# Attention and mixture of experts on one core: one activation table set, and scatter addresses read from eight row buffers

## The edit

A row load now waits for the normalisation of the tile four before and for the landing of the scatter eight before. POOL's residual add stands ahead of the scatter in a step. The step number is counted modulo 8 in place of 4, and the transposed hidden tile uses the front's nT buffers.

```diff
--- before.py
+++ after.py
@@ -30,6 +30,7 @@
 MOE_TILES = T * TOPK // P + E - 1
 TOKEN_TILES = T // P
 RES = D // 2
+LN_EXP_TABLES = 6
 
 GROUPS = [[0]] + [[b, b + 1] for b in range(1, B - 1, 2)] + [[B - 1]]
 GROUP_OF = {b: g for g, bs in enumerate(GROUPS) for b in bs}
@@ -80,6 +81,7 @@
 NWR = 4
 NR = 4
 NV = 3
+XR = 8
 
 
 def block_kernel(nc, x, xt, par, con, dst, weights, out):
@@ -191,17 +193,15 @@
         w_hi = sb("w_hi", [P, 2, NW], F32R)
         w_lo = sb("w_lo", [P, 2, NW], F32R)
         wd = sb("wd", [P, NW])
-        xrow = ring("xrow", [P, ROW], n=RING)
+        xrow = ring("xrow", [P, ROW], n=XR)
         tn = ring("tn", [P, D])
         t32 = ring("t32", [P, P])
         t_hi = ring("t_hi", [P, P], F32R)
         t_lo = ring("t_lo", [P, P], F32R)
         sg = [a[:, :, :].rearrange("p t k -> p (t k)") for a in prob]
         hid = [a[:, :, :].rearrange("p t k -> p (t k)") for a in probT]
-        hidT = ring("hidT", [P, INTER])
+        hidT = nT
         warm = sb("warm", [P, 1])
-        zero_i = sb("zero_i", [P, 1], I32)
-        idx = ring("idx", [P, 1], I32, n=RING)
         ysb = ring("ysb", [P, D], n=RING)
 
         yin = [a[:, :, :].rearrange("p j n -> p (j n)").rearrange("p (t k d) -> p t k d", t=NT, k=TOPK) for a in w_raw]
@@ -257,7 +257,6 @@
                  "cnt_done dn_done dnt_done eidx_done past_done "
                  "ereg_done row_done plan_done warm_done fill_ready fill_done odd_filled whi_done wlo_done "
                  "tn_done xr_ps t32_done thi_done tlo_done g_ps u_ps sg_done hid_done hT_ps hT_sb y_ps ysb_done "
-                 "zero_ready idx_done "
                  "z0_done z_done st3_done mv3_done var3_done rs3_done shift3_done o_done").split()
         sm = {n: sem(n) for n in names}
 
@@ -282,12 +281,12 @@
             first = -(-(depth + RING) // RING) * RING
             turns = (n_items - first) // UNROLL
             for s in range(first):
-                step(s, s % RING, lambda lag, s=s: 0 <= s - lag < n_items)
+                step(s, s % UNROLL, lambda lag, s=s: 0 <= s - lag < n_items)
             with eng.Fori(0, turns) as i:
                 for r in range(UNROLL):
-                    step(i * UNROLL + (first + r), r % RING, lambda lag: True)
+                    step(i * UNROLL + (first + r), (first + r) % UNROLL, lambda lag: True)
             for s in range(first + UNROLL * turns, n_items + depth):
-                step(s, s % RING, lambda lag, s=s: 0 <= s - lag < n_items)
+                step(s, s % UNROLL, lambda lag, s=s: 0 <= s - lag < n_items)
 
         def far(i, n):
 
@@ -365,11 +364,13 @@
 
             def load_rows(s, r, live):
                 if live(0):
+                    r4 = r % RING
+                    at = sp.value_load(rowoff[0:1, bass.ds(s, 1)], min_val=0, max_val=X_ROWS - P)
                     if far(s, RING):
-                        sp.wait_ge(sm["hid_done"], s - (RING - 1))
-                        sp.wait_ge(sm["idx_done"], s - (RING - 1))
-                    at = sp.value_load(rowoff[0:1, bass.ds(s, 1)], min_val=0, max_val=X_ROWS - P)
-                    sp.dma_start(xrow[r][:, :], expert_rows[bass.ds(at, P), :]).then_inc(xr_in[r], 16)
+                        sp.wait_ge(sm["tn_done"], s - (RING - 1))
+                    if far(s, XR):
+                        sp.wait_ge(y_sent[r4], turn(s - XR, r4))
+                    sp.dma_start(xrow[r][:, :], expert_rows[bass.ds(at, P), :]).then_inc(xr_in[r4], 16)
 
             looped_steps(sp, load_rows, MOE_TILES, 0)
 
@@ -571,6 +572,8 @@
             A = nc.scalar.activation
             col = lambda c: params[:, c:c + 1]
             flat = lambda a: a[:, :, :].rearrange("p t d -> p (t d)")
+            nc.scalar.add_instruction(mybir.InstLoadActFuncSet(name=nc.get_next_instruction_name(),
+                                                               act_func_set_id=LN_EXP_TABLES))
             act.wait_ge(sm["para_in"], 16)
             nc.scalar.mul(bq_s[:, :], col(BQ), QSCALE).then_inc(sm["bq_ready"], 1)
             act.wait_ge(sm["bq_ready"], 1)
@@ -967,7 +970,7 @@
 
             def experts(s, r, live):
                 if live(0):
-                    dve.wait_ge(xr_in[r], turn(s, r))
+                    dve.wait_ge(xr_in[r % RING], turn(s, r % RING))
                     if far(s, 2):
                         dve.wait_ge(sm["xr_ps"], s - 1)
                     V.tensor_scalar(tn[r % 2][:, :], xrow[r][:, 0:D], xrow[r][:, C_MEAN:C_MEAN + 1],
@@ -982,7 +985,7 @@
                     V.tensor_tensor(t_lo[i2][:, :], t32[i2][:, :], t_hi[i2][:, :].bitcast(F32), ALU.subtract
                                     ).then_inc(sm["tlo_done"], 1)
                 if live(2):
-                    i, i2, r2 = s - 2, r % 2, (r - 2) % RING
+                    i, i2, r2 = s - 2, r % 2, (r - 2) % XR
                     dve.wait_ge(sm["sg_done"], i + 1)
                     dve.wait_ge(sm["u_ps"], i + 1)
                     if far(i, 2):
@@ -1029,8 +1032,6 @@
         @block.gpsimd
         def _(pool):
             G = nc.gpsimd
-            G.memset(zero_i[:, :], 0).then_inc(sm["zero_ready"], 1)
-            pool.wait_ge(sm["zero_ready"], 1)
             pool.wait_ge(sm["half_ready"], 1)
             pool.wait_ge(sm["dest_ready"], 1)
 
@@ -1054,25 +1055,18 @@
 
             def experts(s, r, live):
                 if live(4):
-                    pool.wait_ge(sm["idx_done"], s - 3)
+                    r4 = r % RING
                     pool.wait_ge(sm["ysb_done"], s - 3)
-                if live(1):
-                    i, r1 = s - 1, (r - 1) % RING
-                    pool.wait_ge(xr_in[r1], turn(i, r1))
-                    if far(i, RING):
-                        pool.wait_ge(y_sent[r1], turn(i, r1) - 16)
-                    G.tensor_tensor(idx[r1][:, :], xrow[r1][:, C_DST:C_DST + 1].bitcast(I32), zero_i[:, :], ALU.add
-                                    ).then_inc(sm["idx_done"], 1)
-                if live(4):
-                    r4 = r % RING
-                    G.indirect_dma_start(
-                        out=moe_rows[:, :], out_offset=bass.IndirectOffsetOnAxis(ap=idx[r4][:, :], axis=0),
-                        in_=ysb[r4][:, :], in_offset=None, bounds_check=last_row, oob_is_err=False
-                    ).then_inc(y_sent[r4], 16)
                 if not isinstance(s, int) or s < 2 * TOKEN_TILES:
                     G.tensor_tensor(xs_flat[:, bass.ds(s * RES, RES)], xs_flat[:, bass.ds(s * RES, RES)],
                                     rows_flat[:, bass.ds(s * ROW + (r % 2) * RES, RES)], ALU.add
                                     ).then_inc(sm["res_done"], 1)
+                if live(4):
+                    G.indirect_dma_start(
+                        out=moe_rows[:, :],
+                        out_offset=bass.IndirectOffsetOnAxis(ap=xrow[(r - 4) % XR][:, C_DST:C_DST + 1].bitcast(I32), axis=0),
+                        in_=ysb[r4][:, :], in_offset=None, bounds_check=last_row, oob_is_err=False
+                    ).then_inc(y_sent[r4], 16)
 
             looped_steps(pool, experts, MOE_TILES, 4)
```

## The program it belongs to

```python
x = layernorm(x + attention(x))               # x: 16 batches x 256 tokens x 128, one head, softmax
h = x + layer_norm(x, ln1) @ attn_w.T
t = layer_norm(h, ln2).reshape(4096, 128)
top_vals, top_idx = top_k(t @ gate_w.T, 2)    # 8 experts, 2 for each token
rw = softmax(top_vals)
out = sum over e of comb[:, e] * ((silu(t @ gate_proj[e].T) * (t @ up_proj[e].T)) @ down_proj[e].T)   # inner width 512
x = layernorm(h + out)
```

## Where the time went without the edit

| | |
|---|---|
| time, median of 3 | 474.45 us (473.22 to 474.63) |
| the profiled execution: its time, its span | 471.38 us, 469.5 us |
| busy: PE, DVE, ACT, POOL | 323.4, 282.2, 224.8, 196.5 us |
| ACT table loads, L619 L621 L656 L658 | 9 on each line, 1283 ns each |
| ACT table loads elsewhere (L575, L664) | 2, 1283 ns each |
| chain that ended last: DMA moe_rows<-ysb,idx | 34% of the span |
| POOL's copy of the indices, L1064 | x71, 214 ns each; idle before 102.4 us, 87.6 of it for the scatter's landing |
| granted PE clock, mean over the span | 0.853 of full |

### One profiled run, no edit

One profiled execution on the slowest core, in us unless ns is written; L12 is line 12 of the kernel. 1 busy time (PEld: TensorE's weight loads), 2 busy tenths in 40 slices (PEclk: granted clock), 3 DMA queues, 4 the chain that ended last, 5 costly groups with the idle time before them and its releaser, 6 DMA issues.

```text
span 469.5 us, 9229 instructions
## 1 busy us (share of the span) xinstructions
PE 323.4 (69%) x1968; PEld 271.6 (58%) x1969; DVE 282.2 (60%) x1091; ACT 224.8 (48%) x485; POOL 196.5 (42%) x307
## 2 busy tenths in 40 slices
PE   5764674854942510699999999999999999991000
PEld 4654564753842410488877777877777777781000
DVE  3566475665666563378765656566565565660993
ACT  3877759669578550244433333343333343430353
POOL 0001242633624537134444444454444454434893
PEclk9987978879777555599999999999999999996555
DMA  8711302302206223111111111111111111102671
GB/s 245 285 47 35 113 25 68 92 19 74 68 31 211 94 66 99 29 41 41 48 34 45 34 45 29 45 35 42 45 34 45 31 33 43 38 29 65 187 238 57
DMA packets 35467, 33.85 MB, mean 72 GB/s; under 512 B 4833, under 2 KB 31845, under 8 KB 35312
## 3 DMA queue, kind: packets, MB, share of 16 engines
q1 hardware_dynamic: 26192, 22.65, 16.8%
q0 software_dynamic: 4320, 8.53, 5.1%
q10 hardware_dynamic: 4928, 2.37, 1.7%
HBM read 20.19 MB, written 11.68 MB: 68 GB/s over the span
## 4 chain that ended last, share of the span: by engine, by line
DMA 40%; issue 15%; PE 15%; DVE 11%; ACT 10%; POOL 5%; POOLq 2%; SPq 1%; ACTq 0%; DVEq 0%
DMA moe_rows<-ysb,idx 34%; DMA w_raw<-weights 3%; POOL idx L1064 3%; PE bank L438 3%; PE bank L505 3%; PE bank_pair L475 2%; ACT L619 2%; ACT L656 2%; POOL expert_rows L1045 2%; ACT prob L646 1%; DVE xs L1004 1%; POOLq L1073 1%; DVE mv L1013 1%; PE bank L453 1%; PE bank L462 1%
## 5 line engine op out<-in xcount | busy, mean ns | idle before, releaser
L1045 POOL DMA_INDIRECT expert_rows<-rows,place x64 | 63.7, 995 | 122.1 <-DVE rows L902 98.6
L1068 POOL DMA_INDIRECT moe_rows<-ysb,idx x71 | 70.5, 992 | 32.0 <-issue 32.0
L562 PE MATMUL bank_pair<-wd,hidT 128*128 x568 | 77.1, 279 | 0.7 <-ACT ysb L688 0.6
L973 DVE TENSOR_SCALAR tn<-xrow 128x128 f32<-128x128 f32 x71 | 25.0, 352 | 82.6 <-DMA xrow<-expert_rows 82.4
L562 PEld LDWEIGHTS bank_pair<-wd,hidT 128*128 128x128 f32 x568 | 68.9, 192 | 2.8 <-issue 1.7
L688 ACT ACTIVATE ysb<-bank_pair 128x128 f32<-128x128 f32 x71 | 19.7, 277 | 104.7 <-PE bank_pair L562 104.7
L523 PE MATMUL bank<-w_hi,t_hi 128*128 x142 | 64.1, 451 | 8.1 <-DVE t_lo L982 6.5
L682 ACT ACTIVATE prob<-bank 128x512 f32<-128x512 f32 x71 | 42.5, 598 | 35.1 <-PE bank L525 34.9
L1064 POOL TENSOR_TENSOR idx<-xrow,zero_i 128x1 int32<-128x1 int32 x71 | 15.2, 214 | 102.4 <-DMA moe_rows<-ysb,idx 87.6
L990 DVE SCALAR_TENSOR_TENSOR probT<-prob,xrow,bank 128x512 f32<-128x512 f32 x71 | 52.7, 743 | 7.7 <-PE bank L525 6.1
L525 PE MATMUL bank<-w_hi,t_lo 128*128 x142 | 57.0, 401 | 0.0
(11 more groups left out here) (161 smaller groups left out, 617.9 us busy)
## 6 DMA issues: line engine op xcount, KB each, us to landing
xrow<-expert_rows SPq DMA_DIRECT2D x71, 66.0 KB, 1.9
w_raw<-weights SPq DMA_DIRECT2D x16, 256.0 KB, 4.5
w_raw<-moe_rows SPq DMA_DIRECT2D x16, 256.0 KB, 3.7
wd<-weights SPq DMA_DIRECT2D x1, 2048.0 KB, 9.6
out<-xs ACTq DMA_DIRECT2D x16, 128.0 KB, 3.1
rows<-rows SPq DMA_DIRECT2D x7, 258.0 KB, 2.8
xT<-xt SPq DMA_DIRECT2D x3, 512.0 KB, 5.4
xs<-x SPq DMA_DIRECT2D x3, 512.0 KB, 5.3
```

Of the source, the lines that this page charges most:

```text
L562: last = mm(banks[7][:, 0:P], hidT[i2][:, c * P:(c + 1) * P], wd[:, bass.ds(w + c * P, P)], start=(c == 0), stop=(c == NC - 1))
L1045: G.indirect_dma_start(out=expert_rows[:, :], out_offset=bass.IndirectOffsetOnAxis(ap=place[:, i, k:k + 1], axis=0), in_=rows[:, i, k, :], ...
L1068: G.indirect_dma_start(out=moe_rows[:, :], out_offset=bass.IndirectOffsetOnAxis(ap=idx[r4][:, :], axis=0), in_=ysb[r4][:, :], in_offset=No ...
```

## A guess before measuring

The front was bound by ACT's table loads, the expert loop by GpSimd's ring of scatter, landing and copy, with PE setting the pace afterwards. 474.45 - 25 (front) - 27 (loop) gave about 422 us, range 408 to 440.

## On the chip

New time over old: 0.8649, so faster.

The kernel after takes 409.71 us (median of 4, 409.03 to 410.33), beside 473.84 us for the kernel before in the same runs: a ratio of 0.8649, 95% interval 0.8622 to 0.8677. The profiled executions span 469.5 and 407.8 us, 61.7 us apart, and two marks divide that difference: the normalisation of the loop's first tile on VectorE and the issue of the last scatter on POOL.

A forecast was written before the change was run, and what follows sets the result against it.

The forecast's parts named there:

- the likeliest case: Whole kernel: 422 us, from 474.45 less 25 in the front and 27 in the expert loop.
- Both mechanisms: Front: ACT's table loads keep VectorE waiting for seeds; loop: GpSimd's scatter, landing and row-number copy form a closed ring.
- both terms of the sum: Gains subtracted from 474.45 us: 25 us in the front and 27 us in the expert loop.
- The discount: Front: only three quarters of VectorE's 33.7 us of waits reach the end, as a weight transfer and other waits remain.
- the count of 62: Expert loop: about 62 of 71 tiles gain 0.44 us each, 27 us.
- the wait as what held the loop: Expert loop: the copy waited 1.28 us for the previous scatter's landing, making scatters follow at 3.28 us.
- The strongest way to the other side: Loop: denser PE gets 1.2 instead of 2.4 GHz; 20 tiles cost 57 us, about 479 us; slower overall given 0.02.

## Review

### Why the prediction was right, and where its sizes were off

The measured 409.7 us against 473.8 us lies inside the range that was given, 408 to 440 us, near its lower end; the likeliest case was put at 422 us. Both mechanisms were as forecast, and both terms of the sum were too small: the front by 6 us and the loop by 3.5 us, as the profiled executions show it (their spans are 61.7 us apart, the medians 64.1 us). The time came out inside the range and not at its middle because both errors went the same way.

The main cause is in two nearly equal halves. One is 36 activation table loads of 1283 ns in the front, because logarithm and exponential came from different sets; the one load of a shared set, added to the kernel before and nothing else, brought it to 439.0 us. The other is a wait on POOL in the expert loop: each scatter stood behind a copy of row numbers that waited for the landing of the scatter just before, so that scatter, landing and copy made a round of 3.28 us, where PE alone needs 2.83; the loop's part of the change alone brought 441.9 us. The two gains, 33.7 and 30.9 us, add to what both gave.

Point by point:

- The front was put at 25 us, three quarters of the 33.7 us that VectorE waited for seeds, on the ground that other waits would take over; by the traces the loop's first tile came 31.2 us earlier (190.75 to 159.60). The discount was the mis-sized term. Loading the set again ahead of the first norm's functions cost 19.6 us, ahead of the second's 9.5 us (21.3 and 11.4 us at the first tile of the traces); VectorE's waits for those seeds had been 21.3 and 12.4 us. So the waits were nearly a measure of the cost, far better than the loads' own time, 23.1 us for each norm. What took over is small: VectorE still waits 3.8 us for the seeds, and a weight transfer of 9.3 us late in the front holds ACT for 5.2 us.
- The loop was put at 27 us, 62 tiles times 0.44 us; by the traces it gave 30.5 us. The step from 3.28 to 2.84 us was right (2.83 measured in mid-loop), the count of 62 was too low. From first to last scatter the 70 intervals averaged 3.224 us before (202.91 to 428.62) and 2.789 us after (171.77 to 367.02), which makes 30.5 us, as if each of the 70 had gained; the first tiles, too, had scatters 3.1 us apart before. From the first tile to the first scatter both kernels take 12.2 us.
- The forecast named the wait as what held the loop. That it was the wait, and not the copy's work or a lack of row buffers, is shown: with the old copy and the old four row buffers, putting the scatter ahead of the copy on POOL gave 442.6 us, and eight buffers for the copied numbers instead of four gave 443.4 us, the same as the whole of the loop's part.
- The eight row buffers are a price of dropping the copy, since a buffer is then held until its scatter has landed. With all else of the change in place, seven take 409.7 us, six 437.4, five 590.5 and four 974.5 us.
- The strongest way to the other side, a lower clock of PE in the denser loop, did not occur: the granted clock in mid-loop was 1.00 of full speed before, with PE busy in 57.44 of 60 us, and after, with PE busy in 50.00 of 50 us.

In the kernel before, a table load starts 0.02 us after the activation before it ends, and the next activation begins 0.01 or 0.02 us after the load. The Trainium skill, ScalarE: Activation LUTs, section "What ACT_TABLE_LOAD costs", puts a load at about 1283 ns and adds a drain of about 1380 ns for every switch to a different set. The first figure is this trace's; no drain shows in the trace, and the measurement decides. By the 2.66 us a switch that the Trainium skill, ScalarE: Activation LUTs, gives in that section, an estimate for the 36 loads is 96 us of ACT's time; the trace has 46.2 us.

After the one load of the kernel after, no other load precedes a logarithm or an exponential. The Trainium skill, ScalarE: Activation LUTs, section "Table sets: the hidden batching unit", says that one set holds both functions, and the traces agree.

### What to carry to other kernels

On an engine that works in order, a wait for a transfer's landing placed ahead of the next transfer's issue makes a round of the two; swap their order, or give the waiting side enough buffers that it waits for an old landing, before buying anything larger. Count the whole round when sizing buffers: it runs from the release of a buffer to the same point of a later tile through every engine in between, and the step from enough to one too few is steep (409.7 to 437.4 us here). For table loads, look for a set that holds all functions of the stage, and price the loads by the waits of the engine that needs the results: here those waits were 33.7 us and the loads 46.2 us, and one load in their place gained 33.7 us.

### What the runs showed of the hardware

The cost of too few row buffers grew faster than one would work out from the run with six, where the way from a scatter's issue over its landing, the next load and PE's step to a later scatter is a round of 9.7 us. With five and four buffers PE idles several microseconds in each round, and its granted clock fell to 0.80 and 0.69 of full speed in mid-loop, where six had 1.00. Gate and up matmuls came each 0.43 us in place of 0.23, the lower of the two levels (1.2 against 2.4 GHz), and the round grew from 9.7 us to about 11.4 us (five rounds of the kernel with four buffers, 499.51 to 556.46). In two of those rounds PE's step was 0.9 and 2.2 us longer, and the rounds 1.1 and 2.3 us: the lower clock is nearly all of the growth.

In the kernel after, a scatter of the loop landed 2.3 us after its issue began (median of 71), of which POOL was busy 0.99 us. The Trainium skill, DMA: Bandwidth & Descriptors, section "Anatomy of one DMA — SWDGE (gpsimd) path", gives about 2.0 us of fixed cost for a transfer issued this way, most of it the receipt of the write. The traces are near that sum and do not show its parts.
